# Layer 1's weighted sum: ACT weights the gathered rows, DVE builds a unit's four plain one-hots in one operation

### What is the reference?

```python
z = x @ Wn
e = edge_attr @ We
score = leaky_relu(s_src + s_dst + s_edge, negative_slope=0.2)
score_exp = jnp.exp(score - max_per[dst])
alpha = score_exp / (denom[dst] + 1e-08)
msg = (z[src] + e) * alpha[:, None]
out = jax.ops.segment_sum(msg, dst, num_segments=n)     # the weighted sum
```

### What was edited?

DVE builds a unit's four one-hots in one `tensor_tensor` of 128 x 512: the iota, repeated for the four steps (`bc_mid`, a broadcast view), is compared with the destination columns, each repeated 128 times (`bc_last`, a broadcast view). The one-hots hold plain zeros and ones. ACT multiplies each step's 128 x 82 rows by the step's weight column into a new ring of four places, `weighted`, which becomes PE's moving operand. GpSimd has no work in this stage, and SP's loads wait for ACT's multiplication of the unit eight before in place of PE's sum.

```diff
--- before.py
+++ after.py
@@ -949,19 +949,15 @@
     with ExitStack() as ctx:
         sb = lambda name, shape, dt=fp32: ctx.enter_context(nc.sbuf_tensor("l1s_" + name, shape, dt))
         WIDE = UNIT * L1W
-        g = sb("rows", [P, UNITS, WIDE + P - L1W])
+        g = sb("rows", [P, UNITS, WIDE])
         col = sb("columns", [P, UNITS, 2, UNIT])
         oh = sb("onehot", [P, 4, UNIT, P])
         zero = sb("zeros", [P, UNIT * P], bf16)
         came = [m.sem(f"l1s_rows_in{q}") for q in range(UNITS)]
-        s_staged, s_oh, s_oh2, s_sum, s_add, s_zero = (
-            m.sem("l1s_" + n) for n in ("staged", "onehot_ready", "other_onehot_ready", "summed", "added", "zeros"))
-        OTHER = UNIT - 1
+        weighted = sb("weighted_rows", [P, 4, WIDE + P - L1W])
+        s_staged, s_oh, s_rows, s_sum, s_add, s_zero = (
+            m.sem("l1s_" + n) for n in ("staged", "onehot_ready", "rows_weighted", "summed", "added", "zeros"))
         block = ctx.enter_context(nc.Block())
-
-        def onehot(eng, unit, k):
-            return eng.tensor_scalar(oh[:, unit.slot % 4, k, :], m.iota[:, :], col[:, unit.slot, 0, k:k + 1],
-                                     col[:, unit.slot, 1, k:k + 1], ALU.is_equal, ALU.mult)
 
         @block.vector
         def _(v):
@@ -971,9 +967,8 @@
                     if fresh:
                         v.wait_ge(s_staged, done(fresh.n))
                         v.wait_ge(s_sum, done(fresh.n, 4))
-                        for k in range(OTHER):
-                            last = onehot(nc.vector, fresh, k)
-                        last.then_inc(s_oh, 1)
+                        nc.vector.tensor_tensor(oh[:, fresh.slot % 4, :, :], bc_mid(m.iota[:, :], UNIT),
+                                                bc_last(col[:, fresh.slot, 0, :], P), ALU.is_equal).then_inc(s_oh, 1)
                     if late:
                         _, (first,) = nc.values_load_multi_w_load_instructions(
                             m.off_row[0:1, bass.ds(late.step, 1)], engines=(mybir.EngineType.DVE,), min_val=0,
@@ -984,7 +979,7 @@
                         v.wait_ge(s_add, done(late.n, 1))
                         nc.vector.tensor_tensor(into, into, m.ps[late.parity][3][:, :], ALU.add).then_inc(s_add, 1)
 
-            nc.vector.memset(g[:, :, WIDE:], 0.0)
+            nc.vector.memset(weighted[:, :, WIDE:], 0.0)
             nc.vector.memset(zero[:, :], 0.0).then_inc(s_zero, 1)
             v.sem_inc(s_oh, CREDIT)
             v.sem_inc(s_add, CREDIT - 1)
@@ -1004,43 +999,40 @@
                             min_val=0, max_val=(UNIT - 1) * P,
                             skip_runtime_bounds_check_because="a step's block is at most one past the step before's")
                     pe.wait_ge(s_oh, done(unit.n))
-                    pe.wait_ge(s_oh2, done(unit.n))
-                    pe.wait_ge(came[unit.slot], 16 * unit.turns)
+                    pe.wait_ge(s_rows, done(unit.n))
                     pe.wait_ge(s_add, done(unit.n, 2))
                     bank = m.ps[unit.parity][3]
                     nc.tensor.matmul(bank[:, :], zero[:, 0:P], zero[:, :], start=True, stop=True,
                                      skip_group_check=True)
                     for k in range(UNIT):
                         last = nc.tensor.matmul(bank[:, bass.ds(slots[j % 2 * UNIT + k], P)],
-                                                oh[:, unit.slot % 4, k, :], g[:, unit.slot, k * L1W:k * L1W + P],
+                                                oh[:, unit.slot % 4, k, :], weighted[:, unit.slot % 4, k * L1W:k * L1W + P],
                                                 start=False, stop=True, skip_group_check=True)
                     last.then_inc(s_sum, 1)
 
         @block.scalar
         def _(act):
             fields = (m.dstS, m.weightS)
+            act.sem_inc(s_rows, CREDIT)
             stage_first(nc, m, act, None, col, fields, s_sum, s_staged)
             with nc.scalar.Fori(0, TRIPS) as trip:
                 for j in range(UNITS):
                     stage_unit(nc, m, act, Unit(trip, j + LEAD), None, col, fields, s_sum, s_staged)
-
-        @block.gpsimd
-        def _(pool):
-            pool.sem_inc(s_oh2, CREDIT)
-            with nc.gpsimd.Fori(0, TRIPS) as trip:
-                for j in range(UNITS):
                     unit = Unit(trip, j)
-                    pool.wait_ge(s_staged, done(unit.n))
-                    pool.wait_ge(s_sum, done(unit.n, 4))
-                    nc.gpsimd.nop(nofuse=True)
-                    onehot(nc.gpsimd, unit, OTHER).then_inc(s_oh2, 1)
+                    act.wait_ge(came[unit.slot], 16 * unit.turns)
+                    act.wait_ge(s_staged, done(unit.n))
+                    act.wait_ge(s_sum, done(unit.n, 4))
+                    for k in range(UNIT):
+                        last = nc.scalar.mul(weighted[:, unit.slot % 4, k * L1W:(k + 1) * L1W],
+                                             g[:, unit.slot, k * L1W:(k + 1) * L1W], col[:, unit.slot, 1, k:k + 1])
+                    last.then_inc(s_rows, 1)
 
         @block.sync
         def _(sp):
             with nc.sync.Fori(0, TRIPS) as trip:
                 for j in range(UNITS):
                     n = trip * UNITS + j
-                    sp.wait_ge(s_sum, done(n, UNITS))
+                    sp.wait_ge(s_rows, done(n, UNITS))
                     sp.dma_start(g[:, j, 0:WIDE], m.d_rows[bass.ds(n * P, P), :]).then_inc(came[j], 16)
```

### What did one profiled run look like?

One profiled execution on the slowest core, in us unless ns is written; L12 is line 12 of the kernel. 1 busy time (PEld: TensorE's weight loads), 2 busy tenths in 40 slices (PEclk: granted clock), 3 DMA queues, 4 the chain that ended last, 5 costly groups with the idle time before them and its releaser, 6 DMA issues. The chain is left out here.

```text
span 9729.1 us, 237356 instructions
## 1 busy us (share of the span) xinstructions
PE 8057.4 (83%) x57804; PEld 7452.2 (77%) x57909; DVE 6714.5 (69%) x21650; ACT 2805.8 (29%) x9022; POOL 5351.9 (55%) x5451
## 2 busy tenths in 40 slices
PE   0499898888757777777748879999996999999998
PEld 0388888888646666666647769999995999999997
DVE  6677777777778989888969943333333777777776
ACT  0255555555423333333312210000001333333332
POOL 0377777777547777777746610000001777777775
PEclk9777777777679999999979989999997999999999
DMA  2211111111157777777744447777772555555554
GB/s 92 95 49 49 49 49 49 49 49 49 35 167 243 243 244 246 242 243 245 243 140 118 118 176 294 291 293 295 294 294 80 127 127 124 125 125 125 124 125 95
DMA packets 1223981, 1512.74 MB, mean 155 GB/s; under 512 B 625943, under 2 KB 840905, under 8 KB 1223019
## 3 DMA queue, kind: packets, MB, share of 16 engines
q1 hardware_dynamic: 974941, 1157.17, 36.1%
q0 software_dynamic: 189072, 284.89, 12.8%
q10 hardware_dynamic: 59904, 69.89, 2.1%
HBM read 1080.92 MB, written 430.32 MB: 155 GB/s over the span
## 5 line engine op out<-in xcount | busy, mean ns | idle before, releaser
L941 POOL DMA_INDIRECT l3rows<-table,l3idx x1664 | 1603.9, 964 | 2411.2 <-ACT l3columns L924 1851.4
L941 POOL DMA_INDIRECT l0rows<-x,l0idx x1664 | 1719.0, 1033 | 577.5 <-issue 507.0
L1690 POOL DMA_INDIRECT node_rows<-table,l1idx x1664 | 1616.6, 971 | 716.7 <-issue 509.2
L1626 PE MATMUL psum<-l1place_rows,l1lane_rows 128*128 128x196 f32 x6656 | 1509.7, 374 | 0.0
L1536 DVE TENSOR_SCALAR l1lane_rows<-iota,l1columns 128x128 f32<-128x128 f32 x3328 | 1189.0, 357 | 187.7 <-PE psum L1626 184.5
L1626 PEld LDWEIGHTS psum<-l1place_rows,l1lane_rows 128*128 128x128 f32 x6656 | 1149.3, 205 | 99.7 <-issue 25.2
L1537 DVE TENSOR_SCALAR l1place_rows<-l1codes,l1columns 128x196 f32<-128x196 f32 x3328 | 1087.8, 327 | 0.0
L1671 ACT COPY acc<-psum 128x392 f32 x1664 | 717.8, 491 | 1096.2 <-PE psum L1626 985.8
L897 DVE TENSOR_TENSOR acc<-acc,psum 128x128 f32 (+1 forms) x3328 | 843.9, 254 | 226.9 <-PE psum L2061 5.2
L1169 PE MATMUL psum<-l0values,l0onehot 128*128 128x128 f32 x3328 | 707.4, 380 | 186.8 <-DVE l0values L1111 186.5
L1624 PE MATMUL psum<-l1zeros 128*128 128x1 bf16 x1664 | 289.0, 174 | 605.5 <-DVE l1place_rows L1537 317.9
(11 more groups left out here) (388 smaller groups left out, 16454.3 us busy)
## 6 DMA issues: line engine op xcount, KB each, us to landing
dr_adj<-d_adj SPq DMA_DIRECT2D x147, 3136.0 KB
d_adj<-acc SPq DMA_DIRECT2D x832, 392.0 KB
d_rows<-node_rows ACTq DMA_DIRECT2D x416, 164.0 KB
l1s_rows<-d_rows SPq DMA_DIRECT2D x416, 164.0 KB
l0dist<-d_ew SPq DMA_DIRECT2D x416, 128.0 KB
l1dst_all<-d_dst SPq DMA_DIRECT2D x104, 512.0 KB
l3dst_all<-d_dst SPq DMA_DIRECT2D x416, 128.0 KB
l3pre<-ea SPq DMA_DIRECT2D x1664, 32.0 KB
```

The source lines that it names most:

```text
L941: nc.gpsimd.indirect_dma_start(g[:, q, k, 0:cols], None, table, bass.IndirectOffsetOnAxis(ap=idx[:, q, k:k + 1], axis=0)).then_inc(gathere ...
L1626: last = nc.tensor.matmul(m.psum[:, bass.ds(up_to(at[2 + k], 5 * 512 + WCOLS), WCOLS)], lane[:, e, k, :], spot[:, e, k, :], start=False, s ...
L1690: nc.gpsimd.indirect_dma_start(rows[:, q, k, 0:D + 2], None, m.table1, bass.IndirectOffsetOnAxis(ap=idx[:, h, at:at + 1], axis=0)).then_in ...
```

### What were the times without the change?

| | |
|---|---|
| time, median of three runs | 9681.78 us (9681.64 to 9688.48) |
| the profiled execution, its own time | 9730.94 us |
| its span in the trace | 9729.1 us |
| the weighted sum, first to last matmul of it | 5054.2 to 5645.2 us, 416 units |
| before the first matmul of it | from 5045.3 us: DVE clears `acc` and the pad |
| busy in 5060:5640 us, of 580 us | DVE 578.2, PE 478.6, ACT 117.7, POOL 362.8 |

### Faster or slower?

Change in run time: -0.51%.

| | before | after |
|---|---|---|
| time, median of six runs | 9681.71 us (9676.94 to 9689.19) | 9633.89 us (9625.77 to 9646.39) |
| ratio | | 0.9949, 95% interval 0.9936 to 0.9962 |
| the profiled execution, its own time | 9730.94 us | 9633.06 us |
| its span in the trace | 9729.1 us | 9631.3 us |
| the weighted sum, first to last weight load of its products | 591.0 us | 541.4 us |

The kernel is 48 us faster, and the stage that the change touches is 49.6 us shorter: the difference lies there. (The two profiled executions also differ by some 50 us before that stage begins, which the timed runs don't show.) The forecast was 79 us.

The account below looks back on a forecast made before the run. The prediction took DVE to pace the weighted sum, at 1.42 us a unit before and 1.23 after (1.20 plus waits with PE). 416 x (1.42 - 1.23) = 79 us off 9681.8 gave 9603 us, range 9572 to 9650.

Parts of the forecast that it names:

- DVE sets the pace of the stage before the change: Weighted sum before the change: DVE, busy 149.55 of 150 us, sets the pace at 1.42 us a unit.
- DVE's new unit is two operations of 0.60 us, 1.20 in all: Weighted sum, DVE after the change: broadcast comparison costs as much as the addition, 0.60 us each, 1.20 us a unit.
- PE follows just under DVE at 1.15 us a unit: Weighted sum, PE: two units began 1.15 us apart when nothing held it long, so PE comes just under DVE's 1.20.
- DVE and PE hold each other up now and then, for 0.03 us a unit: Weighted sum, banks only two deep: occasional mutual waits of DVE and PE bring a unit from 1.20 to 1.23 us.
- ACT's four scaled copies take 0.19 us each, 0.95 us a unit with the column copies: Weighted sum, ACT's new work: four scaled copies of 128x82 at about 0.19 us, about 0.95 with two column copies.
- GpSimd's leaving costs nothing: Weighted sum: GpSimd, busy 94 us and not setting the pace, can leave the stage at no cost in time.
- ACT with 1.6 us a unit as the way to a slower kernel: Weighted sum: ACT's copies and waits don't overlap, ACT paces at 1.6 us a unit, 9755 us; chance of slower 0.06.

### Why the forecast had the direction right and the gain too large

The main cause of the gain: DVE set the pace of the weighted sum at 1.42 us a unit, and the change took its work per unit to 1.20 us (a comparison of 128x512 at 0.60 us from start to start, and the addition at 0.60). With four separate plain one-hots in place of the wide comparison the stage lost only 10.6 us of its 591.0 (one execution); with the wide one 49.6. The main cause of the shortfall: PE's register loads, which two PSUM banks leave uncovered. PE's sequencer reads eight registers before every second unit, 590 ns each time. That holds a unit at 1.30 us, 0.10 above DVE's 1.20, 416 x 0.10 = 42 us (0.085 of the 0.10 went when the loads left the loop); the forecast had put 0.03 there, and the missing 0.07 a unit is about 30 us, the gap between the 79 us forecast and the 48 measured. With the loads made once ahead of the loop, or with four banks and the addition one unit later, a unit took 1.216 and 1.215 us, and the time was 0.9915 and 0.9912 of before in place of 0.9949. Whether four banks alone would do it is open. That the time still fell inside the stated range (9572 to 9650 us) was owed to the range's width: no term of the sum held this loss.

- DVE sets the pace of the stage before the change: right. It was busy 149.55 of 150 us.
- DVE's new unit is two operations of 0.60 us, 1.20 in all: right. The comparison with both operands broadcast took 684 ns, the addition 683. The Trainium skill, "VectorE: DVE Perf Modes", in the section on the TRN2 errata, gives an fp32 tensor_tensor add as (N+151)/0.96 ns, 691 ns for N = 512; the trace agrees to about 1%, for the comparison as for the addition.
- PE follows just under DVE at 1.15 us a unit: this step failed. The 1.15 was one interval between an even unit and the odd one after it, where PE loads no registers. Over a whole trip of eight units, with ACT's multiplications of a unit made one operation and DVE's comparison halved, PE took 10.21 us, 1.28 a unit: intervals of 1.01 to 1.05 without loads, 1.26 to 1.51 with them, and one of 2.02 at the loop's turn. So with two banks PE, and not DVE at 1.20, was the slowest after the change. It was readable before the change, where one interval with loads held 0.52 us of idle time labelled "issue" and the trace lists 208 such loads with a median of 591 ns.
- DVE and PE hold each other up now and then, for 0.03 us a unit: this is the term of the sum that was mis-sized. It measured 0.10. It isn't chance but a fixed pattern of each trip of eight units, worth 0.79 us (10.39 less eight times 1.20). PE, whose units follow after 1.03 us where it loads nothing, can't make a stall good, as it may not start a unit before DVE has added the bank of the unit two back. Slack on DVE doesn't help: DVE and ACT lightened to 119 and 97 busy us of 150 left the unit at 1.28.
- ACT's four scaled copies take 0.19 us each, 0.95 us a unit with the column copies: mis-sized. A copy of 128x82 with a scale column took 348 ns, 0.254 us from start to start (medians), and ACT's unit 1.21 us. It cost little here, since DVE's unit is the same 1.20 and lightening both brought 0.02, but there was no margin left. The interpolation mixed a copy without a scale column (0.09) with an activation that has one (0.42), as if all of the difference were columns. The Trainium skill, "ScalarE: Activation LUTs", in the section on what ACT_TABLE_LOAD costs, gives 186 ns + 0.833 ns a column, 93 ns for each scalar operand read per partition, and an overlap of 93 ns between neighbours; an estimate from these figures for 82 columns is 347 ns, and 254 from start to start, and the trace agrees with both.
- GpSimd's leaving costs nothing: right as far as it went, but its leaving also saved time. With GpSimd's one-hots taken out of the kernel before (the fourth product then uses the third one-hot), the stage was 14.5 us shorter (time 0.9987 of before, 0.9977 to 0.9996).
- ACT with 1.6 us a unit as the way to a slower kernel: it did not happen. ACT's unit took 1.21 us, as neighbouring copies of 348 ns started 0.254 us apart. (The 9755 us put on that way comes to 9757 from its terms, 9681.8 + 416 x 0.18.)

The parts don't add up, as another engine takes over each time. Plain one-hots alone in the kernel before, three on DVE and GpSimd's fourth kept, had the stage 40 us shorter. With the fourth on DVE too, in an operation of its own, and ACT weighting the rows, the stage was only 10.6 us shorter, and the wide operation won the rest again. So a plain one-hot and the wide operation both count: the first saves 60 ns an operation, the second takes a unit's four one-hots from 0.78 us to 0.60.

### What carries over to other kernels?

Before pricing a change that lightens the pacing engine, read the next engine's pace over a whole loop trip, with its register loads and its turn, and not from one good interval: the next engine sets how much of the gain arrives. Where two engines hand over a ring of two buffers, as PE and DVE do here, a fixed stall on one side can be lost each time; here a deeper ring (with a later addition), or moving the stall out of the loop, was worth 36 us where the faster operation had brought 49.6. When a label says what ended a wait, compare its end time with the start that it released; here 0.76 us lay between them, and the rows of PE's own sequencer, a branch of 215 ns and a register load of 588, told what it was doing.

### What did the runs show of the hardware?

A one-hot of 128x128 with a comparison and a multiplication by a second scalar column took DVE 339 ns, and the plain comparison 279 ns; these medians were the same with GpSimd at work and without. GpSimd's own one-hot of the same shape took a median of 903 ns beside DVE's weighted one-hots and 794 ns beside its plain ones, and without GpSimd's one-hots DVE's longest fell from 442 to 350 ns and the stage by 14.5 us, so the two engines slowed each other; by what means stays open. One load of eight registers took PE's sequencer a median of 590 ns. With two banks, and DVE and ACT lightened, four such loads and one turn of PE's loop cost about 2.0 us a trip (10.21 us less eight times 1.03); with four banks and the later addition a unit came to 1.215 us, against DVE's 1.20.
